# Bias transpose and two tangents moved behind the weight transposes in the setup of a gated cross-attention kernel

## What was changed

In the order of TensorE the bias transpose and its wait move behind the twelve pairs, on VectorE the copy of its result behind the twelve `lo` evictions, on ScalarE the wait for the small loads and the two tangents behind the twelve `hi` evictions. The copy, which waited for the first pair, now waits for a semaphore of the bias transpose (`bias_mm`).

```diff
             def _(act):
...
-                act.wait_ge(small_in, 16 * (len(small) + 1))
-                nc.scalar.activation(gate_f[:, :], gate_f[:, :], ACT.Tanh)
-                nc.scalar.activation(gate[:, :], gate[:, :], ACT.Tanh).then_inc(gate_ok, 1)
                 for g in range(N_PAIRS):
                     (hi, _lo), scale = turned_pair(g)
                     act.wait_ge(turned, g + 1)
                     nc.scalar.activation(hi, wkT_ps[:, g % 4, :], ACT.Copy, scale=scale).then_inc(hi_ok, 1)
+                act.wait_ge(small_in, 16 * (len(small) + 1))
+                nc.scalar.activation(gate_f[:, :], gate_f[:, :], ACT.Tanh)
+                nc.scalar.activation(gate[:, :], gate[:, :], ACT.Tanh).then_inc(gate_ok, 1)
                 act.wait_ge(bias_ok, 1)
...
             def _(dve):
-                dve.wait_ge(turned, 1)
-                nc.vector.tensor_copy(biasT[:, :], biasT_ps[:, 0:2 * H]).then_inc(bias_ok, 1)
                 for g in range(N_PAIRS):
...
+                dve.wait_ge(bias_mm, 1)
+                nc.vector.tensor_copy(biasT[:, :], biasT_ps[:, 0:2 * H]).then_inc(bias_ok, 1)
                 dve.wait_ge(bias_ok, 1)
...
             def _(pe):
                 pe.wait_ge(ident_ok, 2)
-                pe.wait_ge(small_in, 16 * 11)
-                nc.tensor.transpose(biasT_ps[:, 0:2 * H], bias_rows[:, :], ident[0:2 * H, 0:2 * H])
                 for g in range(N_PAIRS):
...
                     last.then_inc(turned, 1)
+                pe.wait_ge(small_in, 16 * 11)
+                nc.tensor.transpose(biasT_ps[:, 0:2 * H], bias_rows[:, :], ident[0:2 * H, 0:2 * H]).then_inc(bias_mm, 1)
                 pe.wait_ge(lo_ok, N_WO)
```

More of the change, by code:

```diff
@@ L200, in perceiver_attention @@
             N_CONSTS = 2 * len(xT) + 1
-            every_ok = sem("every_ok")
+            every_ok, bias_mm = sem("every_ok"), sem("bias_mm")
             def turned_pair(g):
```

## The program it belongs to

```python
kv = concatenate([xn, ln], axis=1) @ Wkv + bkv      # 8 heads of 128
q = (ln @ Wq + bq) * DH ** -0.5
attn = softmax(q @ k.T)
x = x + tanh(g_xattn[0]) * ((attn @ v) @ Wo + bo)
x = x + tanh(g_ffn[0]) * ffn(layernorm(x))
...
```

## Baseline

| | us |
|---|---|
| median of 3 runs | 2949.85 (2946.67 to 2951.0) |
| profiled execution | 2959.23, span 2957.2 |
| TensorE busy in the span | 2470.2 (84%) |
| VectorE busy | 1935.1 (65%) |
| ScalarE busy | 1166.6 (39%) |
| TensorE busy, 0 to 20 us | 0.00 |
| TensorE busy, 20 to 40 us | 14.17 |
| TensorE busy, 40 to 60 us | 20.00 |

### Profiler output for the unedited kernel

One profiled execution on the slowest core, in us unless ns is written; L12 is line 12 of the kernel. 1 busy time (PEld: TensorE's weight loads), 2 busy tenths in 40 slices (PEclk: granted clock), 3 DMA queues, 4 the chain that ended last, 5 costly groups with the idle time before them and its releaser, 6 DMA issues. The chain is left out here.

```text
span 2957.2 us, 54408 instructions
## 1 busy us (share of the span) xinstructions
PE 2470.2 (84%) x15863; PEld 2208.8 (75%) x15863; DVE 1935.1 (65%) x5065; ACT 1166.6 (39%) x2504; POOL 1513.4 (51%) x1466
## 2 busy tenths in 40 slices
PE   4799999999999999941697888888867788849999
PEld 4699888888888888830586777777756677638887
DVE  3677888888888888752954444444446666555555
ACT  2344444444444444411134555555532222223332
POOL 0333455555555555452335777777767777413333
PEclk8899999999999999975898999999988877779999
DMA  2000111111111111135507898888864444320001
GB/s 80 26 16 29 43 55 55 54 54 54 54 54 54 54 54 52 42 91 175 196 31 228 264 266 264 267 267 266 268 195 121 136 126 127 89 68 17 11 11 50
DMA packets 251648, 322.70 MB, mean 109 GB/s; under 512 B 47774, under 2 KB 199673, under 8 KB 251546
## 3 DMA queue, kind: packets, MB, share of 16 engines
q1 hardware_dynamic: 216628, 254.48, 28.6%
q0 software_dynamic: 24576, 58.75, 6.8%
q10 hardware_dynamic: 10342, 8.21, 1.0%
HBM read 206.70 MB, written 114.64 MB: 109 GB/s over the span
## 5 line engine op out<-in xcount | busy, mean ns | idle before, releaser
L2081 POOL TENSOR_TENSOR r_w_lo<-r_w_raw,r_w_hi 128x768 fp32r<-128x768 f32 x176 | 324.2, 1842 | 173.3 <-ACT r_w_hi L2100 172.7
L582 ACT ACTIVATE probs<-score_ps,nmax 128x487 f32<-128x487 f32 x224 | 149.6, 668 | 533.6 <-DVE nmax L707 533.6
L1742 POOL DMA_INDIRECT c_got<-slots_out,c_slot x256 | 251.4, 982 | 76.6 <-issue 70.1
L1370 POOL TENSOR_TENSOR L_h_lo<-L_h,L_h_hi 128x512 fp32r<-128x512 f32 x98 | 135.4, 1382 | 301.1 <-ACT L_h_hi L1408 301.1
L524 POOL DMA_INDIRECT slots_in<-z_now,e_slot x256 | 245.9, 961 | 76.1 <-issue 70.4
L2118 DVE TENSOR_TENSOR r_xT_lo<-r_turn_ps,r_xT_hi 128x512 fp32r<-128x512 f32 x176 | 121.7, 691 | 188.5 <-ACT r_xT_hi L2095 188.5
L2100 ACT ACTIVATE r_w_hi<-r_w_raw 128x768 fp32r<-128x768 f32 x176 | 148.7, 845 | 174.2 <-DMA r_w_raw<-in_L_ffn_packed 174.0
L74 PE MATMUL fill_ps<-pT_hi,xn_hi 125*128 125x448 f32 (+1 forms) x512 | 191.3, 374 | 26.3 <-ACT e_odds L656 13.9
L74 PE MATMUL r_up_ps<-r_xT_hi,r_w_hi 128*128 128x256 f32 x704 | 200.6, 285 | 1.1 <-POOL r_w_lo L2081 1.1
L75 PE MATMUL r_up_ps<-r_xT_lo,r_w_hi 128*128 128x256 f32 x704 | 200.4, 285 | 0.0
L76 PE MATMUL r_up_ps<-r_xT_hi,r_w_lo 128*128 128x256 f32 x704 | 200.2, 284 | 0.0
(11 more groups left out here) (362 smaller groups left out, 8353.5 us busy)
## 6 DMA issues: line engine op xcount, KB each, us to landing
r_w_raw<-in_L_ffn_packed SPq DMA_DIRECT2D x176, 384.0 KB, 4.2
r_rows<-slots_in SPq DMA_DIRECT2D x176, 256.0 KB, 3.8
slots_out<-r_y SPq DMA_DIRECT2D x176, 256.0 KB, 4.3
slots_in<-g_zeros SPq DMA_DIRECT2D x64, 256.0 KB, 2.1
ctx_raw<-in_ctx SPq DMA_DIRECT2D x32, 375.0 KB
c_cT<-in_ctx_T SPq DMA_DIRECT2D x32, 368.0 KB
slots_in<-z_now,e_slot POOLq DMA_INDIRECT x256, 2.6
c_got<-slots_out,c_slot POOLq DMA_INDIRECT x256, 2.8
```

The lines of the kernel that those rows point to most:

```text
L582: nc.scalar.activation(probs[n][:, :], score_ps[:, n, 0:KEYS], ACT.Exp, bias=nmax[:, n:n + 1], accum_out=rowsum[:, n:n + 1]).then_inc(exp_ ...
L1370: eng.tensor_tensor(h[n][1][:, :], h32[n][:, :], h[n][0][:, :].bitcast(F32), SUB).then_inc(h_done, 1)
L1742: nc.gpsimd.indirect_dma_start(out=got[p][k][:, :], out_offset=None, in_=ys, in_offset=bass.IndirectOffsetOnAxis(ap=slot_now[p][:, k:k + 1 ...
L2081: nc.gpsimd.tensor_tensor(lo[:, :], buf(w_raw, d)[:, :], hi[:, :].bitcast(F32), SUB).then_inc(w_done, 1)
```

## Measured

About level: a run takes 0.36% less time than it did.

| | before | changed |
|---|---|---|
| median | 2951.0 us (7 runs, 2946.67 to 2956.1) | 2940.18 us (7 runs, 2938.41 to 2943.84) |
| ratio | | 0.9964, 95% interval 0.9954 to 0.9974 |
| profiled execution | 2959.23, span 2957.2 | 2939.07, span 2936.7 |
| next stage's first load issued at | 62.50 | 55.26 |
| TensorE busy, 0 to 20 us | 0.00 | 8.37 |

The kernel is faster by 10.8 us in the medians, with 7.7 to 13.6 us in the interval.

The account below looks back on a forecast made before the run. The prediction took only loads to bound the kernel's start. Small loads at 20.05 us plus 1.2 and 5.1 put the first product at 26.4 us, 7.7 us earlier, with the rest following: 2942.4 us, between 2938.5 and 2946.5.

Parts of the forecast that it names:

- First product of the setup: First bias product on TensorE in the setup, predicted to start at 20.05 + 1.2 + 5.1 = 26.4 us, 7.7 us earlier.
- Its chain from the value bias on: Setup from the value bias's eviction to the first bias product: claimed to stay at 5.1 us, mostly splitting output weights.
- The term ahead of it: After the small loads land: bias transpose, its copy and eviction of the query bias, together about 1.2 us with handovers.
- The landing of the small loads: At the kernel's start, all eleven small loads, for which TensorE and ScalarE wait, were taken to land until 20.05 us.
- The value half of the key/value weights: Load at the kernel's start, issued at about 1.8 us and landing 13.3 us later, at 15.1 to 15.6 us.
- The last pairs: Last four weight pairs in the setup, begun at 15.6 us, done at about 19.5 us with 1 us for trailing eviction.
- The second table load: On ScalarE, a second table load for the tangents, 1.3 us, that may eat some of the gain.
- The path to a slower kernel: TensorE at half clock through all the setup's folds: 11.5 us cost against 7.7 gained, 2954 us; chance of slower 0.03.
- the fast part of the bias products: Part of the setup's bias products on TensorE, claimed to cost 3.5 us more at half clock.

## Review

### Why the prediction was right, and where its terms were off

The forecast was 2942.4 us, between 2938.5 and 2946.5, faster by 7.7 us; measured were 2940.18 us and, in a second set of runs, 2941.29 us. The gain was 10.8 us beside a median of 2951.0 and 8.0 us beside one of 2949.25. The forecast stands 0.25 us above its own sum, as 2949.85 less 7.7 is 2942.15; no term was given for that.

**The main cause.** The twelve transposed weight pairs, with their evictions, now run from 8.4 to 18.7 us, while loads are still landing, instead of from 20 us on, after the last of eleven small loads. From that landing to the next stage's first load the setup takes 34.4 and 34.0 us in two traces of the changed kernel, against 42.6 us before, so 8.2 and 8.6 us less. With TensorE's wait for the small loads put back ahead of the pairs, and the new order kept, it took 42.55 us again and the kernel 2952.42 us, 1.0010 of the time before (1.0000 to 1.0019). That run shows the cause: the overlap, not the order. That 42.55 meets the 42.57 before so closely is partly chance. From the landing to the setup's first product it took 14.95 us, against 14.18 before, so the new order by itself is 0.8 us longer; the rest of the setup happened to be 0.8 us shorter (27.60 against 28.39, in six traces between 27.60 and 28.68). In the same order with the overlap, landing to first product took 5.78 and 5.72 us: the overlap is worth 9.2 us there, and 8.4 after what the order costs.

**Both halves are needed.** The prediction took the two moves as one. With the bias transpose alone moved, TensorE turned four pairs by 12.3 us and then stood 9.63 us, because ScalarE, still waiting in front of its tangents, emptied none of the four buffers: ratio 0.9998 (0.9988 to 1.0008). With the tangents alone moved, TensorE began its first pair at 21.16 us: 1.0002 (0.9993 to 1.0012). This had to be so from the order of the two engines; the runs show it.

**The sum, term by term.** First product of the setup predicted at 26.4 us; measured 26.68 and 25.56. Its chain from the value bias on was put at 5.1 us and took 5.11. The term ahead of it, bias transpose with copy and eviction of the query bias, was put at 1.2 us and took 0.64 (20.93 to 21.57), and 0.59 in the second trace: a copy of 0.18 us that starts 0.32 us after the transpose, and the value bias's eviction another 0.32 us behind it. The landing of the small loads was taken as fixed at 20.05 us; over six traces it lay between 19.76 and 20.97 (in the trace before, ScalarE's first instruction behind it started at 19.93), and it moves the setup's end with it. That is why the first pair of traces showed 7.2 us in the setup, and not the 8.4 us that the two differences above give in the mean. That 26.4 came within 0.3 us of the first trace is partly luck: a landing 0.9 us late made up for a term 0.6 us too long. The value half of the key/value weights, expected at 15.1 to 15.6 us, released its pairs at 14.89 and 15.15. The last pairs were expected done at 19.5 us, half a microsecond ahead of the small loads; they were done at 18.7 (VectorE's last group of splits starts at 16.22 and takes 2.48) and 19.0, which is 2.2 and 0.9 us ahead of them.

**The second table load did not come.** A load of 1.3 us for the tangents was named as a risk. The changed kernel has one load of 1.28 us at 7.51 us, ahead of the first eviction and under the loads, and none at the tangents. The Trainium skill (ScalarE: Activation LUTs, Table sets: the hidden batching unit) says that cheap functions such as copy are in every set of tables; the trace agrees, as the copies and the tangents share one load.

**The clock did not turn against it.** The path to a slower kernel was TensorE at half clock through all of the folds, 2954 us. The granted clock was 0.50 (1.2 GHz) when the bias products began, after 5.75 us idle before the change and 5.47 after it, and 1.00 (2.4 GHz) in the second part of the folds, at 45 to 50 us after the change. First product to next stage took 28.58 us against 28.39. In the price of that path, 3.5 us for the fast part of the bias products stood without a row. In the trace before they ran at 1.00 for about 3.6 us (37.6 to 41.2), one every 0.11 to 0.12 us; at the 0.21 us that they took at 0.50, this part would have cost about 3 us more, an estimate.

**What is scatter.** The two profiles first compared differ by 20.5 us of span, far more than the setup. Past the setup the span was 2894.7 us in the trace before and 2886.7 to 2887.9 in the three kernels that gained nothing (the wait put back, and each half alone), so 7 to 8 us of it belong to that one trace before. The start of the attention, 2.2 us apart in that pair, differs as much between two traces of the same kernel (102.2 and 104.2 us). It goes with dips of the clock: 40 to 45 us after the stage's first load the granted clock read 0.66 before, and 0.97 and 0.68 in the two traces of the changed kernel. Most of the rest lies more than 1300 us into the kernel, between the write of `g_zeros` and the first load of `c_slot`, two buffers of the later stages: 817.0 us before, 810.7 to 811.7 in the three that gained nothing, 806.1 and 809.0 in the changed kernel. The changed kernel's two traces, 2881.4 and 2884.2, are the lowest of the six; whether an earlier end of the setup gives a few microseconds more later stays open. The timed gains of 10.8 and 8.0 us, with intervals of 7.7 to 13.6 and 3.5 to 12.4, both hold the 8.4 us of the setup.

### What to carry to other kernels

One semaphore that counts many loads makes its first user wait for the slowest of them; work that needs none of them belongs ahead of that wait, in the order of every engine it passes through. Moving it on one engine only shifts the wait to the next: here each half was worth nothing and both together 8 us. To size such a move, find where the held work's own data land, and count the gain from the last landing, not from the start of the span.

### What was not expected of the hardware

- The small loads on ScalarE's queue, 0.70 MB in all, the last of them issued at 7.16 us in the kernel before, held TensorE until 20.05 us. That is later than the last of the 1 MB loads on SyncE's queue, issued at 2.32 us, which landed 17.4 us later, at 19.7. Which of the eleven came last isn't shown, as all count up one semaphore. In the first 10.5 us of that trace the two queues moved 432 and 587 packets, by 20 us 1204 and 1856: they advance side by side. The Trainium skill (DMA: Bandwidth & Descriptors, Queues, rings and completion order) says that a DMA engine takes turns between its queues by packets. The counts of the trace are in keeping with that, though no row shows a single turn.
- The granted clock reads 1.00 from the start of every span, while TensorE is idle, and yet in the changed kernel the first sixteen weight loads of the transposes took 3.28 us (0.205 us each) and a later group of twelve 1.29 us (0.108 each). The first pairs come 0.85 us apart with them, later ones as fast as they are evicted. With the bias transpose alone moved, the sixteen loads behind the 9.63 us of standing still took 3.27 us again, with the column still at 1.00. The clock's column doesn't show this step, and what it was is open.
